# Float32 turns of row blocks, and identity products in the first attention, in an eight-core transformer block kernel

## The chip, the cores and the metric

The kernel runs on all 8 NeuronCores of one Trainium2 chip. Each core computes one of the 8 batch elements and exchanges nothing with the others; all start together. The metric is the time on the device, in microseconds, of the slowest core. A core has TensorE (matrix products out of SBUF into PSUM), VectorE, ScalarE and GpSimd (which can't reach PSUM), and DMA queues; SyncE only starts DMAs here. The engines run their own instruction streams in order and wait for each other on semaphores.

## The reference, cut to what matters

```
x = x + tanh(g_xattn[0]) * L0_xattn(layernorm(x), ctx, ctx)          # 32 query heads of 16, 8 key heads
x = x + tanh(g_ffn[0])   * L0_ffn(layernorm(x), router, 8 experts, out_w)   # all experts, top 2 of 8 weighted
x = x + tanh(g_xattn[1]) * L1_xattn(layernorm(x), ctx, Wq, Wkv, Wout)  # 16 causal heads of 32
x = x + tanh(g_ffn[1])   * L1_ffn(layernorm(x), w_gate_up, w_down)   # silu(gate) * up, 2048 wide
```

One core has x of 256 x 512 and ctx of 256 x 128, in float32. The first feed-forward computes all eight 512 x 512 experts with GELU, weights each row's two best, sums, and multiplies the sum by out_w.

## The kernel before, in words

Everything is computed to nearly float32 precision out of 16-bit products: a float32 matrix is held as a high half (rounded to f16 after a scale) and a low half (the rest, in f16), and a product is three f16 products, high x high, low x high and high x low (PRODUCTS). The 256 rows are two row blocks of 128 (st = 0, 1), and a 128 x 512 PSUM bank holds one product of a row block.

**Weights** come in 47 halves of 512 KB through four staging slots (`stage`). ScalarE makes the high half (line 477), VectorE (778) or, for eight of them, GpSimd (391, 393) the low half. SPLITS says where in each engine's stream this stands.

**A turn** is what feeds a row block into a product: its rows must lie across partitions, so TensorE transposes it in four 128 x 128 pieces. In the kernel before, ScalarE writes the high half of the block into `rows` (533, `rows_high`), VectorE the low half (856 or 860, `rows_low`, `hid_low`), TensorE transposes eight f16 pieces into the bank `pT` (1351, `turn_rows`), and ScalarE copies high and low out (543, `turned_out`), raising `t_half` and `t_out`. There are 18 turns: six normalised blocks ("hid", k for the norms 2 to 7), two sums of experts ("mix"), two results of the second attention ("att") and eight pieces of the gated feed-forward ("h", st, m). Products whose first block is turned just ahead (`project_turned`) do the eight products on the high half first and the four on the low half last; others (experts, `down`) need both.

**One bank for all turns.** `pT` also takes the query turns of both attentions ("q1" before the maxima are known, "q2" with them). T_ORDER fixes the order, and `turn_bank` lets TensorE write only when the turn before it has been read (`t_out`). `pM` is a pair of banks for the products, in the order M_ORDER; `product_read` waits for the eviction of one of them.

**The first attention** runs in 16 units (two row blocks, eight key heads) through a loop of 18 steps (STEPS0). In step i TensorE does the first scores by key of unit i (into `pK`), the query turn q2 of unit i+1, which waits for VectorE's maxima (816, `row_max`), scores by row of unit i+2 (into `pR`), the second scores by key, the weighted values of unit i-2 (`weigh`, 1304) and the turn q1 of unit i+3. ScalarE takes exponentials twice (523 in f16, 526 in float32), GpSimd makes their low half (403), VectorE takes maxima and evicts. Steps 3 and 4 also hold K and V of the second attention (1341), steps 13 to 17 the first experts; the first mixed step of that kind is FIRST_EXPERT = 13. The second attention's units stand between other products in slots, written out by hand.

**The end** is the second feed-forward of row block 1: gate, up and down products in a row on TensorE, with five turns between them, and the last addition to x (946).

Gated pieces: `gated_a` is (tanh + 1) * gate into `sg` and `gated_b` the product with up into `h32`.

Of the kernel before, what the change touches and what calls it, by code (L numbers as in the profile page):

```python
# [18 lines left out]
P = 128  # L19
# [10 lines left out]
NE = 8  # L30
# [112 lines left out]
def build(nc, mem, a, out_d):  # L143
# [13 lines left out]
    ident = sb("ident", [P, P], F16)  # L157
# [29 lines left out]
    rows = sb("rows", [P, 2, E], F16)  # L187
# [18 lines left out]
    th, sg, h32 = y[:, 0, :], y[:, 1, :], y[:, 2, :]  # L206
    sb("tenants", [P, 3 * 4096], F16)
    bias_raw, bias_hi = acc[:, 0, :], com[:, 0].rearrange("p k t -> p (k t)")
    o32 = oall1[:, :, 0:D1]
# [41 lines left out]
    rows_hi, rows_lo = sem("rows_hi"), sem("rows_lo")  # L251
# [20 lines left out]
    def rows_like(part, src):  # L272

        return rows[:, part] if len(src.shape) == 2 else rows[:, part].rearrange("p (h d) -> p h d", d=src.shape[2])
# [66 lines left out]
    with nc.Block() as block:  # L341
# [32 lines left out]
        def _(pool):  # L374
# [54 lines left out]
            pool.memset(bias_raw, 0.0).then_inc(bias_zero, 1)  # L429
            pool.wait_ge(wscale_ok, 1)  # L430
# [41 lines left out]
        def _(act):  # L472
# [55 lines left out]
            def rows_high(name, src, scale=1.0):  # L528

                k = ROWS_AT[name]  # L530
                if k >= 1:
                    act.wait_ge(t_done, T_AT[ROWS_ORDER[k - 1]] + 1)
                act.activation(rows_like(0, src), src, ACT.Copy, scale=scale).then_inc(rows_hi, 1)

            def hid_high(k):
                act.wait_ge(xn_ok, k + 1)
                rows_high(("hid", k), xn[:, norm_input(k), :], X_SCALE)

            def turned_out(name, dst):
                turned(name)  # L540
                src = pT[:, :].rearrange("p (a k t) -> p a k t", a=2, t=P)
                for part, ok in enumerate((t_half, t_out)):
                    act.activation(dst[:, part], src[:, part], ACT.Copy).then_inc(ok, 1)  # L543

            def hid_out(k):
                turned_out(("hid", k), hid[:, norm_input(k)])
# [42 lines left out]
            def mix_high(st):  # L589
                act.wait_ge(acc_ok, NE * (st + 1))  # L590
                rows_high(("mix", st), acc[:, st, :])

            def att_high(st):
                act.wait_ge(o32_ok, st + 1)
                rows_high(("att", st), o32)

# [6 lines left out]

            def h_high(st, m):
# [18 lines left out]
            for i in range(STEPS0):  # L623
# [26 lines left out]
                if i == FIRST_EXPERT - 2:  # L650
                    hid_high(2)
# [967 lines left out]
```

## Time and profile before

| | us |
|---|---|
| three timed runs | 267.09, 275.46, 275.61 (median 275.46) |
| the profiled execution, on the device | 263.89 |
| its span, first to last instruction, on the slowest core (core 4) | 262.1 |
| spans of the eight cores | 259.1 to 262.1 |
| busy on core 4: TensorE products | 214.0 |
| VectorE | 186.2 |
| ScalarE | 159.8 |
| GpSimd | 102.4 |

The profile and the trace are of one execution; times in them count from the core's first instruction. "PEclk" is the clock that TensorE was granted, as a share of 2.4 GHz: 0.50 is 1.2 GHz. A row "idle before <- releaser" tells how long the engine had stood still and which instruction ended that. Products overlap in their pipeline, so the duration of one (379 ns for 512 columns) is longer than the distance to the next; the chain's pieces are distances.

### The profile page before, as it was taken

What the parts mean: (1) busy time and instruction counts of PE and PEld (TensorE: products, weight loads), DVE (VectorE), ACT (ScalarE), POOL (GpSimd) and SP (SyncE); (2) the same over time, 40 slices, a digit from 0 to 9 for tenths busy, and PEclk for the clock granted to TensorE, in tenths of its full rate; (3) what the DMA queues carried; (4) which work ended last, traced back from release to release, by engine and by line L of the source; (5) the groups of instructions that cost most, each with busy time, mean ns of one, the idle gap of its engine ahead of it and who ended that gap; (6) DMA issues with size and microseconds to landing.
All of it is one profiled execution on the core that took longest, in us unless ns stands there. A gap on an engine that the chain in (4) does not pass through costs nothing.

```text
span 262.1 us, 4574 instructions; the slowest of 8 cores (259.1 to 262.1 us)
## 1 busy us (share of the span) xinstructions
PE 214.0 (82%) x1748; PEld 120.4 (46%) x1748; DVE 186.2 (71%) x308; ACT 159.8 (61%) x267; POOL 102.4 (39%) x91
## 2 busy tenths in 40 slices
PE   2476796896799965969968898897968889999995
PEld 2344454665565422434436543443646544444441
DVE  5566879988699799585967986899887576134231
ACT  2559779975868933445666977596737763233220
POOL 2316735886337673241672610038834600000000
PEclk9858657557599996899979999999979999999999
DMA  5920422420054502740664470438444000100001
GB/s 133 291 75 3 161 83 81 163 81 3 0 163 160 163 0 58 267 159 1 174 221 167 146 247 9 158 106 235 144 171 153 3 1 3 40 0 3 0 0 40
DMA packets 9357, 26.63 MB, mean 102 GB/s; under 512 B 2406, under 2 KB 2662, under 8 KB 9336
## 3 DMA queue, kind: packets, MB, share of 16 engines
q1 hardware_dynamic: 8904, 26.31, 31.6%
q8 instruction: 14, 0.23, 0.3%
q10 hardware_dynamic: 432, 0.04, 0.1%
q14 instruction: 7, 0.06, 0.1%
HBM read 25.82 MB, written 0.52 MB: 101 GB/s over the span
## 4 chain that ended last, share of the span: by engine, by line
PE 43%; DVE 29%; ACT 16%; issue 7%; POOL 2%; DMA 2%; SPq 0%; ACTq 0%; DVEq 0%; POOLq 0%
PE pM L1330 18%; PE pO L1330 8%; DVE qst L816 5%; DVE w_big L778 5%; ACT w_big L477 4%; DVE acc L931 3%; ACT p L526 3%; PE pM L1320 3%; PE pT L1236 3%; ACT p_hi L523 3%; PE pT L1351 2%; PE pR L1248 2%; PE pM L1341 2%; DVE rows L856 2%; DVE bn L761 2%
## 5 line engine op out<-in xcount | busy, mean ns | idle before, releaser
L1330 PE MATMUL pM<-w_big,hid 128*128 128x512 f16 x360 | 90.2, 395 | 0.9 <-ACT y L559 0.4
L403 POOL TENSOR_TENSOR p_lo<-p,p_hi 128x512 f16<-128x512 f32 x44 | 56.2, 1288 | 44.9 <-ACT p L526 44.6
L1330 PEld LDWEIGHTS pM<-w_big,hid 128*128 128x128 f16 x360 | 34.2, 101 | 38.8 <-issue 5.5
L778 DVE SCALAR_TENSOR_TENSOR w_big<-stage,w_big 128x1024 f16<-128x1024 f32 x27 | 39.6, 1480 | 2.3 <-ACT w_big L477 2.1
L1236 PE MATMUL pT<-ident,qst 128*128 128x128 f16 x128 | 18.0, 252 | 22.7 <-DVE qT L795 9.9
L477 ACT ACTIVATE w_big<-stage 128x1024 f16<-128x1024 f32 x32 | 33.3, 1066 | 3.3 <-DMA stage<-in_weights 3.3
L523 ACT ACTIVATE p_hi<-pK 128x512 f16<-128x512 f32 x44 | 27.0, 614 | 10.5 <-PE pK L1269 4.7
L816 DVE TENSOR_REDUCE qst<-pR 128x2 f16<-128x512 f32 (+1 forms) x48 | 29.2, 645 | 5.5 <-PE pR L1256 2.7
L526 ACT ACTIVATE p<-pK 128x512 f32<-128x512 f32 x44 | 27.3, 620 | 0.0
L391 POOL TENSOR_TENSOR stage<-stage,wscale 128x1024 f32<-128x1024 f32 x8 | 17.3, 2164 | 24.7 <-ACT w_out L477 9.7
L1236 PEld LDWEIGHTS pT<-ident,qst 128*128 128x128 f16 x128 | 9.6, 106 | 33.3 <-DVE qst L816 16.7
L379 POOL TENSOR_TENSOR rstd<-mean_var,minus_half 128x1 f32<-128x1 f32 x8 | 4.8, 599 | 47.7 <-DVE mean_var L765 47.7
L1351 PE MATMUL pT<-ident,rows 128*128 128x128 f16 x144 | 11.9, 229 | 9.3 <-DVE rows L860 5.7
L1304 PE MATMUL pO<-vst,p_hi 128*128 128x17 f16 (+1 forms) x352 | 17.5, 175 | 1.8 <-DVE oall L826 1.5
L931 DVE SCALAR_TENSOR_TENSOR acc<-y,gate,acc 128x512 f32<-128x512 f32 x14 | 16.5, 1182 | 3.3 <-ACT y L559 2.6
L1304 PEld LDWEIGHTS pO<-vst,p_hi 128*128 128x128 f16 x352 | 16.5, 99 | 4.4 <-issue 2.5
L1248 PE MATMUL pR<-kT,qT 112*128 112x256 f16 x64 | 17.3, 373 | 1.4 <-DVE qT L795 1.4
L543 ACT ACTIVATE hT<-pT 128x512 f16<-128x512 f16 x16 | 8.8, 611 | 14.0 <-PE pT L1351 14.0
L1269 PE MATMUL pK<-qT,kT 128*128 128x256 f16 x64 | 16.9, 359 | 0.0
L1351 PEld LDWEIGHTS pT<-ident,rows 128*128 128x128 f16 x144 | 9.5, 102 | 15.0 <-DVE rows L860 7.2
L1304 PE MATMUL pO<-vst,p_lo 128*128 128x17 f16 (+1 forms) x176 | 15.9, 174 | 0.0
L962 DVE SCALAR_TENSOR_TENSOR y<-y,pM 128x512 f32<-128x512 f32 x8 | 5.5, 683 | 14.4 <-ACT y L602 14.4
(163 smaller groups left out, 375.4 us busy)
## 6 DMA issues: line engine op xcount, KB each, us to landing
stage<-in_weights SPq DMA_DIRECT2D x47, 512.0 KB, 4.1
x<-in_x SPq DMA_DIRECT2D x2, 256.0 KB, 5.2
out<-x SPq DMA_DIRECT2D x2, 256.0 KB, 2.0
sel<-in_sel SPq DMA_DIRECT2D x1, 320.0 KB, 10.3
ctx<-in_ctx SPq DMA_DIRECT2D x1, 128.0 KB, 2.3
ident<-in_ident ACTq DMA_DIRECT2D x1, 32.0 KB, 2.4
big_ident<-in_big_ident SPq DMA_DIRECT2D x1, 32.0 KB, 8.7
mask_row<-in_mask_row SPq DMA_DIRECT2D x1, 32.0 KB, 8.4
```

The lines of the kernel that those rows point to most:

```text
L403: pool.tensor_tensor(p_lo[:, u % P_SLOTS], p32[:, u % RAW_SLOTS], p_hi[:, u % P_SLOTS], ALU.subtract).then_inc(plo_ok, 1)
L477: act.activation(weight_half(n, 0), stage[:, n % W_SLOTS], ACT.Copy, scale=W_SCALE).then_inc(w_hi_ok, 1)
L523: act.activation(p_hi[:, u % P_SLOTS], pK[u % 2][:, :], ACT.Exp, scale=scale)
L526: act.activation(p32[:, u % RAW_SLOTS], pK[u % 2][:, :], ACT.Exp, scale=scale).then_inc(exp_done, 1)
L778: dve.scalar_tensor_tensor(weight_half(n, 1), stage[:, n % W_SLOTS], W_SCALE, weight_half(n, 0), ALU.mult, ALU.subtract).then_inc(w_ok[n % ...
L816: dve.tensor_reduce(shift, pR[r][:, :, 0:width], AX.X, ALU.max, negate=True).then_inc(max_ok, 1)
L931: dve.scalar_tensor_tensor(acc[:, st], y[:, u % Y_SLOTS], scalar, acc[:, st], ALU.mult, ALU.add).then_inc(acc_ok, 1)
L1236: ins = pe.transpose(to[:, k * P:(k + 1) * P], src, ident[:, :])
L1248: ins = pe.matmul(pR[r][:, j, :], qT1[0:EXTRA0, n % 2, j, :], kT0[0:EXTRA0, r, g, :], start=True, stop=True)
L1304: ins = pe.matmul(pO[:, width * h:width * (h + 1)], weights, values[:, q], start=(c == 0 and i == 0), stop=(c == len(us) - 1 and i == len( ...
L1330: ins = pe.matmul(to[:, 0:w.shape[-1]], cols[:, p, k, :], w[:, q, k, :], start=(first and k == 0 and i == 0), stop=(last and k == KC - 1 a ...
L1351: ins = pe.transpose(to[:, (part * KC + k) * P:(part * KC + k + 1) * P], rows[:, part, k * P:(k + 1) * P], ident[:, :])
```

## The change

Two edits in one.

**Turns in float32.** TensorE transposes the float32 block itself: four pieces instead of eight, into the same bank, now read as float32 (`pT32`, which shares the bank of `pT`). A float32 identity `ident32` is made by GpSimd at the start. ScalarE writes the high half straight out of PSUM into its place (`turned_out`, one instruction, `t_half`), and VectorE subtracts it from PSUM for the low half (`turned_low`, `t_out`). `rows` and the high halves out of SBUF are gone. The calls of `hid_low`, `com_low` and `h_low` in VectorE's stream stand later than their counterparts, since they now follow the turn. The attention's result gets a buffer of its own (`att32`), and `h32` gets two.

**Identity products.** `spin` multiplies the identity by itself, 512 columns wide, into a PSUM bank that is free, and nothing reads the result: 12 of them ahead of the first attention's loop, into `pK`, and 19 in its steps 0 to 11, into the `pM` banks (`spin_beside`, which waits for the last eviction of that bank).

```diff
-    ident = sb("ident", [P, P], F16)
+    ident, ident32 = sb("ident", [P, P], F16), sb("ident32", [P, P], F32)
-    rows = sb("rows", [P, 2, E], F16)
+    att32 = sb("att32", [P, E], F32)
+        pT32 = ps("pT32", [P, E], F32, early)
...
-            def turned_out(name, dst):
+            def turned_out(name, dst, scale=1.0):
                 turned(name)
-                src = pT[:, :].rearrange("p (a k t) -> p a k t", a=2, t=P)
-                for part, ok in enumerate((t_half, t_out)):
-                    act.activation(dst[:, part], src[:, part], ACT.Copy).then_inc(ok, 1)
+                act.activation(dst[:, 0], turned32(), ACT.Copy, scale=scale).then_inc(t_half, 1)
...
+            def turned_low(name, dst, scale=1.0):
+
+                dve.wait_ge(t_half, ROWS_AT[name] + 1)
+                dve.scalar_tensor_tensor(dst[:, 1], turned32(), scale, dst[:, 0],
+                                         ALU.mult, ALU.subtract).then_inc(t_out, 1)
...
+            def spin(to, n=1):
+
+                for _ in range(n):
+                    pe.matmul(to[:, :], ident[:, :], ident[:, :].unsqueeze(1).to_broadcast([P, KC, P]), start=True, stop=True)
+
+            def spin_beside(name):
+                product_read(pe, name)
+                spin(pM[M_AT[name] % 2])
...
-                pe.wait_ge(rows_lo, ROWS_AT[name] + 1)
-                to = turn_bank(name)
-                for part in range(2):
-                    for k in range(KC):
-                        ins = pe.transpose(to[:, (part * KC + k) * P:(part * KC + k + 1) * P],
-                                           rows[:, part, k * P:(k + 1) * P], ident[:, :])
...
+                turn_bank(name)
+                for k in range(KC):
+                    ins = pe.transpose(pT32[:, k * P:(k + 1) * P], source[:, k * P:(k + 1) * P], ident32[:, :])
                 ins.then_inc(t_done, 1)
...
+            spin(pK[0], 6)
             q_turn("q1", 0)
+            spin(pK[1], 2)
...
             keys0(3)
+            spin(pK[0], 3)
             q_turn("q2", 0)
+            spin(pK[1], 1)
...
+            spin_at = [("keys0", 2), ("keys0", 3), ("ctx",), ("ctx",), ("k", 1)] + [("v", 1)] * (FIRST_EXPERT - 6)
             for i in range(STEPS0):
                 if i < UNITS0:
                     scores_by_key(i, 0)
+                if i < len(spin_at):
+                    spin_beside(spin_at[i])
...
                 if i + 3 < UNITS0:
                     q_turn("q1", i + 3)
+                if 5 <= i < len(spin_at):
+                    spin_beside(("v", 0))
```

TensorE's stream from the turned keys to the first scores, before (`kst` are the keys, `qst` the queries):

```order
L1197 MATMUL pMT0<-ident,kst0 128x128 x8
L1197 MATMUL pMT1<-ident,kst0 128x128 x8
L1236 MATMUL pT<-ident,qst 128x128 [waits t_out,qlo_ok]
L1236 MATMUL pT<-ident,qst 128x128
L1248 MATMUL pR0<-kT0,qT1 128x256 [waits t_out,m0_out]
```

and after:

```order
L1164 MATMUL pMT0<-ident,kst0 128x128 x8
L1164 MATMUL pMT1<-ident,kst0 128x128 x8
L1189 MATMUL pK0<-ident 128x512 x6
L1212 MATMUL pT<-ident,qst 128x128 [waits t_out,qlo_ok]
L1212 MATMUL pT<-ident,qst 128x128
L1189 MATMUL pK1<-ident 128x512 x2
L1224 MATMUL pR0<-kT0,qT1 128x256 [waits t_out,m0_out]
```

Six and two identity products have come between; nothing has changed places. VectorE's stream around the sum of the experts of row block 0 (`acc`), before:

```order
L931 SCALAR_TENSOR_TENSOR acc<-y,gate,acc 128x512 [waits acc_ok,m0_out]
L856 TENSOR_TENSOR rows<-acc,rows 128x512 [waits rows_hi]
L891 TENSOR_SCALAR logit<-pM 128x8 [waits m_done]
L873 TENSOR_REDUCE best<-logit 128x1 [waits m1_out]
L878 TENSOR_TENSOR first<-logit,best 128x8 [waits gate_chain]
```

and after, from the row in which the low half is made:

```order
L867 TENSOR_TENSOR best<-best 128x1 [waits gate_chain]
L818 SCALAR_TENSOR_TENSOR com<-pT,com 128x512 [waits t_half]
L845 TENSOR_TENSOR second<-rest,best 128x8 [waits gate_chain]
```

The low half has moved behind the first nine operations on the gates of row block 1. VectorE's stream behind the seventh norm (row block 0, ahead of the second attention's queries of block 1), before:

```order
L860 SCALAR_TENSOR_TENSOR rows<-xn,rows 128x512 [waits rows_hi]
L972 SCALAR_TENSOR_TENSOR y<-pM,y 128x512 [waits m_done,m0_out]
L778 SCALAR_TENSOR_TENSOR w_big<-stage,w_big 128x1024 [waits w_hi_ok] x3
L856 TENSOR_TENSOR rows<-y,rows 128x512 [waits rows_hi]
L962 SCALAR_TENSOR_TENSOR y<-y,pM 128x512 [waits th_ok]
```

and after:

```order
L942 SCALAR_TENSOR_TENSOR y<-pM,y 128x512 [waits m_done,m0_out]
L818 SCALAR_TENSOR_TENSOR hid<-pT,hid 128x512 [waits t_half]
L737 SCALAR_TENSOR_TENSOR w_big<-stage,w_big 128x1024 [waits w_hi_ok] x3
L932 SCALAR_TENSOR_TENSOR y<-y,pM 128x512 [waits th_ok,m1_out]
```

The subtraction still stands ahead of the three weight splits, but waits for the copy of the turned block now; the one on the gated block has left this place and follows the queries' own low half.

## Rows read from the trace of the kernel before

**Rows 1.** Cores: span, and mean clock granted to TensorE.
```profile
core 0: 259.6 us, clock 0.920
...
core 4: 262.1 us, clock 0.883
```
**Rows 2.** The page's chain that ended last, shares by engine.
```profile
PE 43%; DVE 29%; ACT 16%; issue 7%; POOL 2%; DMA 2%; SPq 0%; ACTq 0%; DVEq 0%; POOLq 0%
```
**Rows 3.** Stretches, core 4: length, busy us (instructions) of each engine, PEclk, DMA share.
```profile
10.00:22.00 12.00, 8.08 (x51) 5.58 (x52) 7.36 (x21) 7.52 (x14) 4.94 (x9) 0.57 0.39 118
22.00:42.00 20.00, 14.88 (x162) 9.53 (x159) 15.83 (x29) 16.94 (x33) 11.15 (x14) 0.74 0.25 82
42.00:58.00 16.00, 13.61 (x161) 9.85 (x162) 14.57 (x29) 14.36 (x29) 12.59 (x10) 0.50 0.39 131
...
210.00:260.00 50.00, 47.89 (x274) 23.01 (x270) 19.36 (x29) 16.68 (x28) 0.55 (x1) 1.00 0.02 6
```
**Rows 4.** Timeline, TensorE at the start, with idle time before.
```profile
10.24 0.27 PE L1236 MATMUL pT<-ident,qst 128*128 128x128 f16 x2 [2.51 <-DVE qst L790]
...
11.87 1.01 PE L1248 MATMUL pR<-kT,qT 112*128 112x256 f16 x4 [1.35 <-DVE qT L795]
...
14.67 0.39 PE L1236 MATMUL pT<-ident,qst 128*128 128x128 f16 x2 [0.73 <-DVE qst L816]
```
**Rows 5.** The chain in order of time: start, us, what.
```profile
15.07 0.85 PE pR L1248 x4
...
18.11 0.43 PE pR L1248 x2
...
29.59 2.56 PE pM L1341 x6
...
70.72 2.35 PE pM L1330 x6
...
254.43 0.45 PE pT L1351 x8
```
**Rows 6.** Lines on core 0: ns min/median/max, first and last start.
```profile
L1341 PE MATMUL pM<-w_kv,cxT x12: 379/379/634, 29.4 to 35.6; 128*128 128x512 f16 x12
...
L844 DVE TENSOR_TENSOR x<-x,oall x2: 1241/1872/2504, 57.1 to 87.9; 128x512 f32<-128x512 f32 x2
```
**Rows 7.** The same lines on core 4.
```profile
L1341 PE MATMUL pM<-w_kv,cxT x12: 631/632/634, 29.4 to 37.4; 128*128 128x512 f16 x12
...
L844 DVE TENSOR_TENSOR x<-x,oall x2: 1241/1872/2504, 59.2 to 91.1; 128x512 f32<-128x512 f32 x2
```
**Rows 8.** Timeline, steps 3 and 4, core 4.
```profile
32.38 0.42 PE L1236 MATMUL pT<-ident,qst 128*128 128x128 f16 x2
...
32.88 0.69 DVE L951 SCALAR_TENSOR_TENSOR w_big<-pM,w_big 128x512 f16<-128x512 f32 x1
```
**Rows 9.** Groups by line and form: busy us, mean ns, idle before.
```profile
L1351 PEld LDWEIGHTS pT<-ident,rows 128*128 128x128 f16 x144 | 9.5, 102 | 15.0 <-DVE rows L860 7.2 <-DVE rows L856 4.5 <-issue 1.0
...
L543 ACT ACTIVATE hid<-pT 128x512 f16<-128x512 f16 x12 | 6.5, 592 | 7.1 <-PE pT L1351 7.1
...
L582 ACT ACTIVATE w_big<-pM 128x512 f16<-128x512 f32 x2 | 1.2, 597 | 1.5 <-PE pM L1341 1.5
```
**Rows 10.** Timeline, fourth norm to first mix.
```profile
100.11 0.68 DVE L860 SCALAR_TENSOR_TENSOR rows<-xn,rows 128x512 f16<-128x512 f32 x1
...
112.60 0.63 ACT L533 ACTIVATE rows<-acc 128x512 f16<-128x512 f32 x1 [1.73 <-DVE acc L931]
113.27 1.83 DVE L856 TENSOR_TENSOR rows<-acc,rows 128x512 f16<-128x512 f32 x1 [0.70 <-ACT rows L533]
...
116.51 1.67 PE L1320 MATMUL pM<-w_out,com 128*128 128x512 f16 x7
```
**Rows 11.** Timeline, weight halves and splits behind the seventh norm.
```profile
170.47 3.88 ACT L477 ACTIVATE w_big<-stage 128x1024 f16<-128x1024 f32 x4
...
172.10 3.49 DVE L778 SCALAR_TENSOR_TENSOR w_big<-stage,w_big 128x1024 f16<-128x1024 f32 x3
```

More of the change, by code:

```diff
@@ L270, in bank, with turned32 @@
         return pM[M_AT[name] % 2]
-    def rows_like(part, src):
-        return rows[:, part] if len(src.shape) == 2 else rows[:, part].rearrange("p (h d) -> p h d", d=src.shape[2])
+    def turned32():
+        return pT32[:, :].rearrange("p (k t) -> p k t", t=P)
     def product_read(engine, name):
@@ L747, in _ @@
                 gate_tanh(1, m)
-                h_high(1, m)
-                h_out(1, m)
+                if m >= 1:
+                    h_out(1, m - 1)
+            h_out(1, FM - 1)
         @block.vector
@@ L1074, in _ @@
             accumulate(0, 7)
-            rows_low(("mix", 0), acc[:, 0, :])
             gates_a(1)
+            com_low(("mix", 0))
             gates_b(1)
@@ L1101, in _ @@
             divide1(0)
-            rows_low(("att", 0), o32)
             accumulate(1, 4)
             accumulate(1, 5)
+            com_low(("att", 0))
             accumulate(1, 6)
             accumulate(1, 7)
-            rows_low(("mix", 1), acc[:, 1, :])
             update(("out", 0))
             statistics(5)
+            com_low(("mix", 1))
             normalise(5)
+            splits("expert", 1, 6)
             hid_low(5)
-            splits("expert", 1, 6)
             splits("expert", 1, 7)
@@ L1124, in _ @@
             q1_low(1)
+            h_low(0, 0)
             gated_b(0, 1)
@@ L1160, in _ @@
             for m in range(FM):
-                gated(1, m)
-                h_low(1, m)
+                gated_a(1, m)
+                if m >= 1:
+                    h_low(1, m - 1)
+                gated_b(1, m)
+            h_low(1, FM - 1)
             last_update(1)
@@ L1345, in turn_rows @@
             def turn_rows(name):
-                pe.wait_ge(rows_lo, ROWS_AT[name] + 1)
-                to = turn_bank(name)
-                for part in range(2):
-                    for k in range(KC):
-                        ins = pe.transpose(to[:, (part * KC + k) * P:(part * KC + k + 1) * P],
-                                           rows[:, part, k * P:(k + 1) * P], ident[:, :])
+                kind = name[0]
+                if ROWS_AT[name] == 0:
+                    pe.wait_ge(ident32_ok, 1)
+                if kind == "hid":
+                    pe.wait_ge(xn_ok, name[1] + 1)
+                    source = xn[:, norm_input(name[1]), :]
+                elif kind == "mix":
+                    pe.wait_ge(acc_ok, NE * (name[1] + 1))
+                    source = acc[:, name[1], :]
+                elif kind == "att":
+                    pe.wait_ge(o32_ok, name[1] + 1)
+                    source = att32[:, :]
+                else:
+                    product_read(pe, ("up", name[1], name[2]))
+                    source = h32[(FM * name[1] + name[2]) % 2]
+                turn_bank(name)
+                for k in range(KC):
+                    ins = pe.transpose(pT32[:, k * P:(k + 1) * P], source[:, k * P:(k + 1) * P], ident32[:, :])
                 ins.then_inc(t_done, 1)
```

97 lines of the change are left out of this document (31 added, 66 removed).

## The prediction

> **What bounds the kernel now.** I read the cores first. They end between 259.1 and 262.1 us, and core 4, the slowest, has the lowest mean clock, 0.883 against 0.920 on core 0 [rows 1]. The eight cores don't exchange anything, so the slowest sets the time. The chain that ended last is 43% TensorE, 29% VectorE and 16% ScalarE [rows 2]: no engine bounds the whole, stages do. The table of stretches shows three kinds [rows 3]. From 10 to 58 us (most of the first attention) the granted clock means 0.50 to 0.74, so TensorE is mostly at 1.2 GHz, and VectorE and ScalarE are each busy for 79 to 91% of 22 to 58. From about 70 to 210 the three engines hand over to each other, with ten turns of row blocks between them. From 210 to the end TensorE is busy 47.89 of 50 us at 2.4 GHz, and nothing else matters. Of the clock I trust the durations more than the column: core 4 made K and V at 632 ns a product and core 0 at 379 [rows 6, 7].
>
> **The identity products: what they cost.** There are 31, each a 128x512 product, 12 before the loop over units and 19 in its steps 0 to 11. At 1.2 GHz six such products in a row take 2.56 us [rows 5], 0.43 each, and at 2.4 GHz half of it, 0.21. The first six (2.56 us) go where TensorE idled 2.51 us for VectorE before the first query turn [rows 4]: nothing. The two behind it (0.4 to 0.9) stand in the idle 1.35 us ahead of the first scores: nothing. The next three (0.64 or 1.28) meet an idle 0.73 [rows 4]: 0 to 0.5 us. The last one stands on the path: 0.2 to 0.4. In a step, the product stands ahead of the second query turn, which waits for VectorE's maxima anyway. Two bring a wait with them: the product of step 4 waits until VectorE has read the K product, at 33.57, while the turn behind it started at 32.38 [rows 8], and that of step 5 does the same for V. Behind them queue the next query turn, the scores by row and the second scores by key. ScalarE is then at the weights and the first exponentials of the step, so I put 0.3 us on each of these, at most 1.2 (33.57 minus 32.38).
>
> **What they may give.** If the clock is at 2.4 GHz from the first scores on, each streaming piece of the chain halves. To 21.7 us these are 1.01, 0.85 and five like the 0.43, together 4.0 [rows 4, 5]: minus 2.0. K and V: two pieces of 2.56 [rows 5]: minus 2.6. At 70.7 us the second half of the first expert takes 2.35 [rows 5], and I put the turned keys and scores ahead of it at as much again: minus 2.3. Between 42 and 58 VectorE carries the chain, so 0.6 there. Full price: 7.5 us. How much of that reaches the end can be read from two cores that differ by luck: core 0 made K and V at 379 ns a product (median), core 4 at 632; both began them at 29.4; core 0 started its first addition to x at 57.1, core 4 at 59.2, and they end 2.5 us apart [rows 1, 6, 7]. What half the K and V products gained reached the end nearly whole. I take 80% of 7.5, less 0.9 for the costs above: 5.1 if the clock holds all the way. In 22 to 42 us it was up for about half the time (mean 0.74 [rows 3]), from 42 to 58 never, and one or two short products a step are all that is added there; so I forecast that it holds for most but not all of the stage: **minus 4.0 us**. Bounds: minus 7.5, and plus 1.5 if it never rises.
>
> **The turns in float32: what goes.** Eighteen turns. On ScalarE each loses the high half from SBUF (0.63 [rows 10]) and one of two copies out of PSUM (0.59 [rows 9]), and the remaining copy reads float32 from PSUM, which has 0.60 in the evictions of K [rows 9]. Eighteen times 0.63 + 0.59 is 22 us of ScalarE's 160. VectorE keeps 18 subtractions; they now read PSUM, for which the trace has 0.69 (float32 PSUM and an f16 tensor in [rows 8]), against 0.68 from SBUF [rows 10]. In the first mix the SBUF form took 1.83 [rows 10], with GpSimd at work beside it; no subtraction that reads PSUM was stretched like this. From a finished row block to the first product on it the old way is high 0.63, low 0.69, turn, copy 0.55; the new one turn, copy 0.60. So 1.3 us leaves each turn that is waited for. The low half comes 0.7 later than before relative to the high one, and the products on it come after eight others (1.7 us), or for the experts and the down products after the whole turn.
>
> **The turn itself** is the unknown: no row shows a float32 product on TensorE. Eight f16 transposes take 0.45 us at 2.4 GHz (the one at 254.43 [rows 5]), 0.056 each. Lower bound: four at the same price, 0.22. Upper bound: each float32 one made of four passes, sixteen times 0.056 is 0.9; with the weights of each pass loaded in the open (0.10 each by the row of weight loads [rows 9]) 2.5. I take 0.45, as twice the bytes for half the count, nearest to the row. The Trainium skill speaks on both sides: "FP8 and Floating Point Precision", under TensorE Precision Notes, has true FP32 as four passes through the array, while "TensorE: Matmul & The Clock Gate", in its Terms, has a transpose mode four times faster for FP32. By the first the turn is at the 0.9, by the second at the 0.22; no run here shows either yet.
>
> **Where it falls on the path.** (1) Third norm, 64 us: high and low left the stretch between the normalised block and the turn, but VectorE now stops in its queue for turn and copy, with the key copies, two weight splits and the next maxima behind it: minus 0.8. (2) Fourth norm, 100 us: the subtraction of 0.68 stood ahead of the weight split that the seventh expert waited for [rows 10], and it has moved behind: minus 0.6. (3) First mix: the block is finished at 112.6, the mix started at 116.51 [rows 10]. Now: turn 0.45, copy 0.60, handoffs 0.15 and three products 0.65 that were in the way before too: 114.3. VectorE does its nine small gate operations (0.2 each) ahead of the low half, which is then at 115.2, and the mix asks for it at 116.0. Minus 2.2. (4) From 120 to 157 VectorE and the weights carry it: nothing more, nothing back. The first attention block in it was turned only when TensorE came free: nothing. (5) Fifth to seventh turn, 159 to 175: VectorE keeps the same work and gates the second mix's addition: minus 0.5. The seventh norm turns against us: its subtraction stands ahead of VectorE's three weight splits (3.49) and now waits for ScalarE's copy, behind four weight halves (3.88 us [rows 11]). That delays these splits by up to 2.6 us, but 2.0 us of an old subtraction leave the same queue ahead of the queries: 0 net, plus 1 at worst. (6) Second half attention: minus 0.8 from a lighter ScalarE. (7) Tail: seven turns stand wholly on TensorE's path, at equal price: 0; minus 1.6 at 0.22, plus 3.2 at 0.9. The last one now ends in copy and subtraction, 1.3 us against six products of 1.29 that hide it: plus 0.1. Sum: 0.8 + 0.6 + 2.2 + 0.5 + 0.8 - 0.1, **minus 4.8 us**; bounds minus 8 and plus 1 without the unknown turn.
>
> **Sum.** 263.9 us of the profiled execution (span 262.1) minus 4.0 minus 4.8 is 255.1, a ratio of 0.967. The three timed runs lie at 267.09, 275.46 and 275.61: their median is 11.6 us above the profiled execution of the same kernel. I apply the ratio to the median: 275.46 x 0.967 = 266.4 us.
>
> **Rivals.** In terms of the profiled execution:
> A, forecast: both halves work, 252 to 258.
> B, the turn at four passes (0.9): 0.45 more in the tail seven times and some 1.5 us elsewhere, 260; within 2%. For it: no row of a float32 product; against: none either, so its chance comes from the distance to my value alone. It is what the page on precision would give.
> C, the clock doesn't hold: the identity products are 31 more things to do, and the slow stretches remain. Then plus 0.5 to 1.5 instead of minus 4: 260. For it: between 42 and 58 us the clock stayed at 1.2 GHz while TensorE was busy 85% of the time [rows 3].
> D, slower: the turn's weight loads don't overlap and it takes more than 1.7 us. From there seven turns in the tail eat the whole 8.8. At 2.5 us: plus 14 in the tail and 6 elsewhere, minus 8.8: 275.
> E, both better than priced: clock high throughout and a turn of 0.22: 250.
>
> **How the numbers follow.** A 0.45, E 0.12, B 0.13, C 0.18, D 0.12. A and E are faster by over 2%, which is about what a measurement of this kernel can tell from no change, and I put a little of B and C there as well: faster 0.60, within 2% 0.28, slower 0.12. The range must hold A, E and most of B and C, and the runs of one kernel alone reach from 263.9 to 275.6: the low end is A's 252 at the profiled level, the high end B and C at the median's (0.985 x 275.46 = 271) and a little more: 252 to 275.
>
> **What would show it.** Right: four-transpose turns of about 0.45 us; no subtraction near 1.8 us; the mix's first product 1.7 us behind the last accumulation; a granted clock near 1.00 from 12 to 70 us, K and V at 379 ns a product; cores within 2 us of each other; the tail as long as before, 49 us. Wrong: turns of 0.9 or more, slices of the first attention still at 0.5, or VectorE idle at 170 us for ScalarE's copy longer than 3 us with the queries' turn later than before.

## The result, and the profile after

The changed kernel takes 257.59 us (median of 6 runs, 256.51 to 259.07). Against the kernel before, measured beside it, the ratio is 0.970, with a 95% interval of 0.966 to 0.974. The forecast ratio was 0.967. The forecast time of 266.4 us was 8.8 too high: it put that ratio on 275.46 us, a median of three runs, while 15 of the 17 executions of the kernel before that were measured beside e1 took 264.0 to 267.8; from the profiled execution's 263.9 the same ratio gives 255.1. In some executions the cores of one die run at a lower clock and end later: the ratios leave such executions out, and where too few others are left none is given.

The ratio came out, but its two terms did not. The experiments give the turns in float32 the whole gain, some 8 us where 4.8 were forecast, and the identity products nothing that can be told from zero (0.4% of the time at most), where 4.0 us were forecast.

The cores of the changed kernel (those that answer to [rows 1], and two more) lie 6.3 us apart, where within 2 had been forecast:

```profile
core 0: 257.2 us, clock 0.934
core 1: 252.4 us, clock 0.946
...
core 4: 250.9 us, clock 0.959
core 5: 255.4 us, clock 0.947
```

The chain of the changed kernel's page, which answers to [rows 2]. VectorE has more of it than before and ScalarE less, and a transfer has 4%:

```profile
PE 40%; DVE 36%; ACT 11%; issue 5%; DMA 4%; POOL 2%; ACTq 0%; DVEq 0%
```

The stretches of core 4, which answer to [rows 3] (length, then busy us and instructions of TensorE, its weight loads, VectorE, ScalarE and GpSimd, then the granted clock). The clock in 42 to 58 us is 1.00, where it was 0.50; from 58 to 73 us, behind the last identity product (at 58.5 us), it is 0.77:

```profile
10.00:22.00 12.00, 7.30 (x65) 4.52 (x64) 8.66 (x21) 8.81 (x16) 6.12 (x11) 1.00 0.31 97
22.00:42.00 20.00, 14.09 (x186) 9.42 (x185) 17.47 (x30) 17.32 (x33) 11.25 (x13) 0.91 0.33 101
42.00:58.00 16.00, 11.39 (x189) 8.61 (x186) 15.31 (x29) 14.86 (x31) 13.83 (x10) 1.00 0.33 108
58.00:73.00 15.00, 12.59 (x150) 8.67 (x147) 12.82 (x30) 9.66 (x17) 8.58 (x9) 0.77 0.23 72
```

The last turn on the chain of core 0 of the changed kernel: four float32 transposes in 0.45 us, copy, subtraction, and the products behind them. In the f16 form eight transposes took the same 0.45 [rows 5]:

```profile
249.34 0.45 PE pT L1340 x4
249.79 0.02 issue
249.81 0.60 ACT hT L532
250.42 0.02 issue
250.44 0.70 DVE hT L818
```

The first mix on TensorE of core 0, which answers to [rows 10]. VectorE's last addition to the block ended at 113.72 us; the turn is at 114.04, the mix's first product at 115.37, 1.65 us behind the block, as forecast (1.7). Its last four products wait 0.33 us for VectorE's low half, which is there 3.8 us behind the block on each of the eight cores and not 2.6, as forecast: one of the small gate operations ahead of it took 1.7 us instead of 0.2:

```profile
114.04 0.60 PE L1340 MATMUL pT<-ident,acc 128*128 128x128 f32 x4
...
115.37 1.89 PE L1296 MATMUL pM<-w_out,com 128*128 128x512 f16 x8
117.59 1.04 PE L1296 MATMUL pM<-w_out,com 128*128 128x512 f16 x4 [0.33 <-DVE com L818]
```

To see where time goes or comes from, I read eight marks on every core of one profiled execution of each kernel: the starts of VectorE's eight additions to x (both halves of the first attention, then first mix, first attention output, second mix, second attention output, and the two last ones). These are the medians over the eight cores, in us:

| kernel | att 0 | att 1 | mix 0 | out 0 | mix 1 | out 1 | last 0 | last 1 |
|---|---|---|---|---|---|---|---|---|
| before | 58.5 | 89.1 | 118.3 | 159.8 | 166.5 | 217.7 | 225.1 | 258.0 |
| changed | 58.1 | 88.8 | 115.3 | 153.2 | 159.5 | 210.7 | 216.9 | 250.1 |
| turns only (e1) | 58.3 | 88.5 | 114.9 | 152.8 | 159.1 | 210.6 | 216.8 | 249.9 |
| products only (e2) | 57.0 | 88.4 | 116.6 | 158.5 | 165.1 | 215.9 | 223.3 | 256.2 |

### The profile page after: what moved, and what is told of

It reads as the page before. It is cut to its first block, busy times and chain, and to the rows that moved or that the text cites. A ratio compares the mean times of both kernels' runs of the same rounds, so it can differ in the third digit from the quotient of the medians.

```text
span 257.2 us, 4448 instructions; the slowest of 8 cores (250.9 to 257.2 us)
## 1 busy us (share of the span) xinstructions
PE 210.8 (82%) x1707; PEld 118.1 (46%) x1707; DVE 184.2 (72%) x308; ACT 141.6 (55%) x231; POOL 105.1 (41%) x92
## 4 chain that ended last, share of the span: by engine, by line
PE 40%; DVE 36%; ACT 11%; issue 5%; DMA 4%; POOL 2%; ACTq 0%; DVEq 0%
PE pM L1306 17%; DVE w_big L737 8%; PE pO L1306 8%; DVE qst L775 6%; PE pM L1296 5%; DMA g_raw<-in_g_ffn 4%; ACT w_big L479 3%; PE pT L1340 2%; ACT p L528 2%; DVE acc L898 2%; ACT p_hi L525 2%; DVE w_out L737 2%; DVE qT L754 2%; PE pO L1280 2%; PE pR L1224 2%
## 5 line engine op out<-in xcount | busy, mean ns | idle before, releaser
L403 POOL TENSOR_TENSOR p_lo<-p,p_hi 128x512 f16<-128x512 f32 x44 | 58.2, 1335 | 36.4 <-ACT p L528 36.3
L737 DVE SCALAR_TENSOR_TENSOR w_big<-stage,w_big 128x1024 f16<-128x1024 f32 x27 | 40.4, 1508 | 1.6 <-ACT w_big L479 1.6
L1212 PE MATMUL pT<-ident,qst 128*128 128x128 f16 x128 | 15.8, 227 | 19.6 <-DVE qT L754 10.2
L1212 PEld LDWEIGHTS pT<-ident,qst 128*128 128x128 f16 x128 | 8.9, 99 | 29.0 <-DVE qst L775 16.0
L583 ACT ACTIVATE y<-pM 128x512 f32<-128x512 f32 x8 | 4.8, 606 | 21.7 <-PE pM L1306 17.0
L898 DVE SCALAR_TENSOR_TENSOR acc<-y,gate,acc 128x512 f32<-128x512 f32 x14 | 14.3, 1018 | 2.4 <-ACT y L548 2.0
L548 ACT ACTIVATE y<-pM 128x512 f32<-128x512 f32 x11 | 6.5, 593 | 13.9 <-PE pM L1362 7.9
L1280 PEld LDWEIGHTS pO<-vst,p_lo 128*128 128x128 f16 x176 | 14.0, 97 | 0.3
L1224 PE MATMUL pR<-kT,qT 112*128 112x256 f16 x64 | 13.6, 304 | 0.4 <-DVE qT L754 0.4
L1245 PE MATMUL pK<-qT,kT 128*128 128x256 f16 x64 | 13.5, 295 | 0.0
```

The source lines that it names most:

```text
L403: pool.tensor_tensor(p_lo[:, u % P_SLOTS], p32[:, u % RAW_SLOTS], p_hi[:, u % P_SLOTS], ALU.subtract).then_inc(plo_ok, 1)
L737: dve.scalar_tensor_tensor(weight_half(n, 1), stage[:, n % W_SLOTS], W_SCALE, weight_half(n, 0), ALU.mult, ALU.subtract).then_inc(w_ok[n % ...
L898: dve.scalar_tensor_tensor(acc[:, st], y[:, u % Y_SLOTS], scalar, acc[:, st], ALU.mult, ALU.add).then_inc(acc_ok, 1)
L1212: ins = pe.transpose(to[:, k * P:(k + 1) * P], src, ident[:, :])
L1224: ins = pe.matmul(pR[r][:, j, :], qT1[0:EXTRA0, n % 2, j, :], kT0[0:EXTRA0, r, g, :], start=True, stop=True)
L1280: ins = pe.matmul(pO[:, width * h:width * (h + 1)], weights, values[:, q], start=(c == 0 and i == 0), stop=(c == len(us) - 1 and i == len( ...
```

## First question: which half pays?

**e1** is the changed kernel without identity products (all four calls ahead of the loop and both in it are gone):

```
-            spin(pK[0], 6)
...
-                if i < len(spin_at):
-                    spin_beside(spin_at[i])
```

> The changed kernel without any of its 31 identity products; the turns in float32 stay. Theory (both halves pay, about evenly, as the prediction's sum has it: turns minus 4.8 us, products minus 4.0): about 0.982 of the kernel before. Rival 1 (the whole gain of 3% comes from the turns, the products are only more work): 0.97 or a little under, as the whole change. Rival 2 (the whole gain comes from the clock that the products hold up): 1.00. The granted clock from 22 to 58 us should fall back towards 0.5 to 0.75 on most cores, and K and V products to 630 ns on some of them.

Measured: 256.98 us, ratio 0.967 (0.961 to 0.972), the same as the whole change. Rival 1 it is. The clock fell back as expected; the time did not notice.

**e2** is the kernel before with those 31 products and the turns in f16:

```
+            spin(pK[0], 6)
             q_turn("q1", 0)
...
+                if i < len(spin_at):
+                    spin_beside(spin_at[i])
```

> The kernel before with the 31 identity products at the same places; turns stay in f16. Theory: 4.0 us off, 0.985 of the kernel before. Rival 1 (all from the turns): 1.00 to 1.005. Rival 2 (all from the clock): 0.97. In the trace the stretch from 42 to 58 us should have a clock near 1.00, as in the changed kernel.

Measured: 266.01 us, ratio 1.000 (0.997 to 1.004): rival 1 again. Yet the products did what they are there for. Core 4 of e2, to be held against [rows 3] of the same core:

```profile
22.00:42.00 20.00, 13.27 (x194) 9.57 (x194) 18.08 (x32) 18.48 (x35) 11.53 (x14) 1.00 0.32 107
42.00:58.00 16.00, 13.14 (x195) 9.81 (x195) 15.29 (x28) 15.04 (x30) 13.48 (x10) 0.89 0.30 101
```

At a clock of 1.00 TensorE is busy 13.27 of 20 us, VectorE 18.08 and ScalarE 18.48. The two are the ones that are full there. From 42 to 58 us the clock went from 0.50 to 0.89 and VectorE's work in the stretch only from 14.57 to 15.29 us. The chain of work that ended last, followed back on that core, says the same: of core 4's 36 us from 22 to 58 TensorE has 11.2 before and 0.5 in e2, VectorE 12.3 and 30.3. It went through the K products for 2.56 us before [rows 5]; in e2 it stays on VectorE at that place:

```profile
29.38 1.22 DVE qst L788
...
30.80 0.60 DVE w_big L951
```

So what TensorE gains becomes idle time of TensorE, and it is not the products' own time that eats the gain: they are hardly on the chain. Taken over all runs compared the median core of e2 ends at 261.0 us against 261.4 of the kernel before (all its executions of this case), the slowest at 264.1 against 263.9.

**e3** keeps the 12 products ahead of the loop, **e4** the 19 in it:

```
 e3:                                      e4:
-                if i < len(spin_at):     -            spin(pK[0], 6)
-                    spin_beside(...)     -            spin(pK[1], 2)  (and 3, 1)
```

> The changed kernel with only the 12 identity products ahead of the loop over units; the 19 in its steps are left out. If the ones ahead of the loop raise the clock and the real work then holds it, this is as fast as the whole change, 0.970. If the ones in the steps are what holds it, it lies near the kernel with the turns alone (0.982 by the prediction's sum), with the clock of 22 to 58 us low again.

> The changed kernel with only the 19 identity products in steps 0 to 11; the 12 ahead of the loop are left out. If those in the steps carry the gain: 0.970 to 0.973, the start to 22 us as slow as in the kernel before (about 1 us later at the first query units), and the clock of 42 to 58 us near 1.00. If they don't: 0.982, as with the turns alone.

Measured: e3 257.11 us, 0.968 (0.963 to 0.973); e4 257.67 us, 0.970 (0.966 to 0.975). Neither can be told from e1. In e4 the clock from 22 to 58 us was 0.89 to 1.00 on all eight cores, and the first attention's mark stood at 58.8 us against 58.3 in e1, where it was 0.50 to 0.91. In the marks the products ahead of the loop look worth 0.8 us (57.5 in e3) and those in it cost 0.5; one execution each can't settle sizes like these.

**e5** takes out the two products that brought waits (steps 4 and 5):

```
-                if i < len(spin_at):
+                if i < len(spin_at) and i not in (4, 5):
```

> The changed kernel without the two identity products that bring a wait of their own (the one of step 4, behind VectorE's reading of the K product, and the first one of step 5, behind its reading of V). The runs so far say that the products raise the clock and give no time. Theory W (the two waits, 1.6 to 2.8 us of TensorE each in the traces, eat what the clock gives): 1 to 2 us faster than the changed kernel, 0.963 to 0.966 of the kernel before. Theory V (TensorE's speed does not matter there, since VectorE and ScalarE are busy 95% of 22 to 52 us, so neither the clock nor those waits reach the end): the same as the changed kernel and the one without products, 0.967 to 0.970.

Measured: 257.9 us, 0.968 (0.962 to 0.975). Theory V. The waits were real and longer than the 0.3 us each of the prediction. Core 4 of the changed kernel, from 22 to 58 us (us in total, times, longest):

```profile
PE pM L1189 <- DVE w_big L918: 2.6, 1, 2.6
...
PE pM L1189 <- DVE vst L918: 1.0, 1, 1.0
```

Neither they nor what they cost the next turns reached the end.

## Second question: what does a turn cost, and where?

**e6** makes every turn twice, on the kernel of e1:

```
-                for k in range(KC):
+                for k in [k for _ in range(2) for k in range(KC)]:
                     ins = pe.transpose(pT32[:, k * P:(k + 1) * P], ...)
```

> The kernel with the turns in float32 and no identity products, every one of the 18 turns of row blocks made twice over into the same bank, so 0.44 us more of TensorE each at 2.4 GHz. If, as predicted, only the seven turns of the tail stand wholly on TensorE's path and about six of the others partly: 3.1 us in the tail and 1 to 2 us ahead of it, so 0.982 to 0.986 of the kernel before (against 0.967 with single turns). A rival in which every one of the eighteen stands on the path: plus 7.9 us, 0.997. One in which none does: 0.967.

Measured: 0.988 (0.982 to 0.994). Its median core ends at 257.05 us over the runs compared, e1's at 253.05: plus 4.0. On the chain of core 2 the last turn now shows

```profile
246.52 0.89 PE pT L1340 x8
```

and from the first of the last two additions to the second it is 34.9 us on core 0 (220.03 to 254.89) against 33.1 in e1 (216.74 to 249.86): four turns, 1.7 us, the same on every core. The two turns ahead of them cost 0.87 us on every core, and the second attention's last turn 0.44. The price of 0.45 and "seven turns stand wholly on TensorE's path" hold; about 1 us is left for the other eleven. In the marks it lies between the first attention output and the second mix (7.17 us against 6.29, two turns) and in the stage ahead of that (38.4 against 37.9 on five cores, more on the others). The tail neither gained nor lost by the form of the turn.

## Third question: where do 3.6 us between 118 and 160 us come from?

From the table, before to e1, stage by stage: first attention minus 0.6 in all; to the first mix minus 2.8; **to the first attention output minus 3.6**; second mix minus 0.4; second attention plus 0.3; to the first last addition minus 1.2; rest plus 0.2. Sum minus 8.1. The prediction had "nothing" at the bold one. VectorE of core 1 before and GpSimd beside it, then VectorE and GpSimd of core 0 in e1, at the same work:

```profile
126.61 4.91 DVE L931 SCALAR_TENSOR_TENSOR acc<-y,gate,acc 128x512 f32<-128x512 f32 x2
...
126.11 2.34 POOL L391 TENSOR_TENSOR stage<-stage,wscale 128x1024 f32<-128x1024 f32 x1 [4.79 <-ACT w_wout L477]
128.52 2.45 POOL L393 TENSOR_TENSOR w_wout<-stage,w_wout 128x1024 f16<-128x1024 f32 x1
```
```profile
121.98 0.74 DVE L898 SCALAR_TENSOR_TENSOR acc<-y,gate,acc 128x512 f32<-128x512 f32 x1
122.64 0.68 DVE L818 SCALAR_TENSOR_TENSOR hid<-pT,hid 128x512 f16<-128x512 f32 x1
123.25 1.78 DVE L898 SCALAR_TENSOR_TENSOR acc<-y,gate,acc 128x512 f32<-128x512 f32 x1
...
122.18 2.30 POOL L391 TENSOR_TENSOR stage<-stage,wscale 128x1024 f32<-128x1024 f32 x1 [4.10 <-ACT w_wout L479]
```

Before, both additions take 2.4 us on each of the eight cores, and each ends 0.5 to 0.6 us after one of GpSimd's two instructions does (those end at 128.45 and 130.97). In e1 the first addition starts just ahead of GpSimd and takes 0.74; the subtraction behind it reads PSUM and takes its 0.68 with GpSimd at work; only the second addition waits. The Trainium skill, "SBUF — State Buffer", section "SBUF: two separate sides", says that VectorE with two SBUF inputs and a GpSimd instruction that reads SBUF exclude each other for a whole instruction, whichever starts first. The rows agree: an addition (y and the accumulator) has two such inputs, the new subtraction one.

**e7** tests that on the kernel before, with its f16 turns:

```
-    POOL_LO = {14, 16, 18, 22, 24, 36, 38, 40}
+    POOL_LO = {14, 16, 18, 24, 36, 38, 40}
```

> The kernel before, with the low half of one weight (the second half of the attention output projection, split around 126 us) made by VectorE and not by GpSimd. In the kernel before, both additions of expert outputs at 126.6 us took 2.4 us on every core while GpSimd worked on that weight, against 0.74 alone; with the turns in float32 they met it differently and took 0.74 and 1.78. Theory S (VectorE is slowed by GpSimd's work beside it, and that is where 2.3 of the 3.6 us between the first mix and the first attention output came from): VectorE pays 1.2 us for the split and gets back up to 3.3, so the addition to x at 159.8 comes 0.5 to 2 us earlier and the ratio is 0.993 to 0.998. Rival (the long additions have another cause): they stay at 2.4 us and the kernel is 1.2 us slower, 1.005.

Measured: 263.98 us, 0.989 (0.984 to 0.994). On all eight cores the two additions take 0.74 us. Core 1:

```profile
125.47 0.74 DVE L931 SCALAR_TENSOR_TENSOR acc<-y,gate,acc 128x512 f32<-128x512 f32 x1
126.14 1.22 DVE L778 SCALAR_TENSOR_TENSOR w_wout<-stage,w_wout 128x1024 f16<-128x1024 f32 x1
127.27 0.74 DVE L931 SCALAR_TENSOR_TENSOR acc<-y,gate,acc 128x512 f32<-128x512 f32 x1
```

The stage from first mix to first attention output is 39.0 us by the medians, before 41.5. One more split of 1.2 us on VectorE made the kernel faster. So theory S is shown. Nor did the weight come in time only now: TensorE first reads it at 156 us on core 0, 26 us after GpSimd had finished it. The turn's removed steps moved VectorE's additions against GpSimd's instructions, and that is the larger part of the 3.6 us, but how much of it is less sharp. By the rows it is 2.3 (two additions of 2.40 became 0.74 and 1.78). By the stages it is 1.6: with that half on VectorE in both forms (39.0 here, 37.0 in e10 below, whose late gates leave this stage as it was), 2.0 us of the difference stay. Of these, 0.7 is the high half of the fifth norm's turn, which VectorE waited for (0.70 before the subtraction at 122.60 on core 1), and 0.3 lies between the second attention's result and the addition to x (6.62 us before, 6.33 in e1, on every core). The prediction had both under its point 4, at nothing. The remaining 0.3 to 1.0 was not pursued.

## Fourth question: what else is there to be had?

**e8** moves the wait for four gate scalars out of the start, and VectorE's scalings of them with it (base: e1):

```
-            act.wait_ge(gates_in, 32)
-            act.activation(tanh_g[:, :], g_raw[:, :], ACT.Tanh).then_inc(gates_ok, 1)
             act.wait_ge(q0_const, 1)
             q0_high(0)
...
+                if i == 1:
+                    act.wait_ge(gates_in, 32)
+                    act.activation(tanh_g[:, :], g_raw[:, :], ACT.Tanh).then_inc(gates_ok, 1)
```

The reason stands in the changed kernel's ScalarE, core 0 and then core 4:

```profile
11.55 0.21 ACT L593 ACTIVATE tanh_g<-g_raw 128x4 f32<-128x4 f32 x1 [7.57 <-DMA g_raw<-in_g_ffn]
11.66 0.61 ACT L495 ACTIVATE qst<-xn 128x512 f16<-128x512 f32 x1
...
7.62 0.20 ACT L593 ACTIVATE tanh_g<-g_raw 128x4 f32<-128x4 f32 x1 [3.95 <-DMA g_raw<-in_g_ffn]
```

> The kernel with the turns in float32 and no identity products, with ScalarE's wait for the four gate scalars and their tanh moved from ahead of the first query block to step 1 of the loop, and VectorE's three scalings of them to step 2. In the traces so far ScalarE stands 4.0 to 7.6 us for that small transfer ahead of its first query work, and on the slowest core of the changed kernel that came 3.4 us later than on the fastest. Theory: the start gets 0 to 1 us earlier on most cores and 3 us on the worst, so the slowest core gains 1 to 2 us: 0.960 to 0.964 against 0.967. Rival (x and the keys land as late as the gates, or the slack of 22 to 58 us swallows it): 0.967.

Measured: 256.04 us, 0.963 (0.956 to 0.971). Over the runs compared the slowest core ends at 254.4 against 255.2 in e1: in the right direction and within the noise of 4 and 5 runs. That transfer explains the spread of the cores in part: it had landed 3.9 us later on core 0 of the changed kernel than on core 4, and core 0 made its first exponentials 4.7 us behind core 4 (19.93 and 15.22) and ended 6.3 us behind it. With the wait moved, the cores of e8 still lie 4.3 to 5.1 us apart.

**e9** and **e10**, on the base of e8, ask how far the finding of e7 carries:

```
 e9:   POOL_LO = set()
 e10:  POOL_LO = {14, 16, 18, 24, 36, 38, 40}
```

> The kernel with the turns in float32, no identity products and the late gates, and with all eight low weight halves that GpSimd makes given to VectorE. Theory S (GpSimd's work beside it slows VectorE's SBUF work more than it takes off it): VectorE pays 8 times 1.21 us, 9.7, and gets back what stretches its other splits (27 at a mean of 1.48 instead of 1.21: 7.3 us), its additions (14 at 1.02 instead of 0.74: 3.8 us), less the part of that which GpSimd's low halves of the probabilities cause; GpSimd itself takes 2 + 2.5 us for a half that VectorE makes in 1.2. Net between minus 2 and plus 3 us, 0.955 to 0.975; at 0.955 to 0.962 moving work to GpSimd was a loss on the whole. Rival (only halves that meet f32 additions are worth moving): 0.968 or above, slower than the late gates alone (0.963).

> The same base (turns in float32, no identity products, late gates) with only the one half of around 124 us given to VectorE, the edit that gained 1.1% on the kernel before. There two additions of 2.4 us became 0.74. Here the two took 0.74 and 1.78, so only 1.04 is to be had for the 1.21 us paid: 0 to plus 0.5 us, 0.963 to 0.965. If it gains 1% here as well, the reason given for it (what VectorE does beside GpSimd's work) is not the whole of it.

Measured: e9 scattered from 251.0 to 262.7 us and gives no ratio; its profiled execution took 251.02 us, 0.946 of the 265.2 us that the kernel before took on the same chip (mean of five runs). That is below the range of either theory, but one execution. Nearly all of that lies in one stage: from the second half of the first attention to the first mix 20.3 us by the medians, against 26.1 in e8. e10: 257.33 us, 0.969 (0.964 to 0.974); its stage from first mix to first attention output is 37.0 us against 37.9, but the whole can't be told from e8.

**e11** changes two orders in VectorE's queue (base e8):

```
+            com_low(("mix", 0))
             gates_a(1)
-            com_low(("mix", 0))
...
+            splits("mix", 1)
             hid_low(6)
-            splits("mix", 1)
```

> The same base with two orders in VectorE's queue changed: the low half of the first mix's turn ahead of the nine gate operations, and the low half of the seventh norm's turn behind the two or three weight splits it stood ahead of. The stages tell the two apart. First: between the second addition of the first attention and the first mix's addition (26.1 us at the median core with late gates) 0.5 to 1 us less, as the mix asks for its low half later than it is there now only by a little. Second: the splits come 1.6 us earlier, as in the kernel before, and the stage from the second mix's addition to the second output addition (51.2 us) 0 to 1 us shorter, if those splits set it; if the queries' low half does, it is longer by up to 3. Together 0.958 to 0.963 against 0.963.

Measured: 252.9 us, 0.952 (0.946 to 0.958), better than expected. The first order gives nothing: 26.1 us in its stage, as in e8. The second is worth 3.5: second mix to second attention output 47.7 us, against 51.2 in e8 and 51.2 before. VectorE of core 4 in e8, then in e11 (the seventh norm's low half is the row with hid<-pT,hid):

```profile
162.25 0.69 DVE L819 SCALAR_TENSOR_TENSOR hid<-pT,hid 128x512 f16<-128x512 f32 x1 [1.84 <-ACT hid L532]
162.86 5.83 DVE L738 SCALAR_TENSOR_TENSOR w_big<-stage,w_big 128x1024 f16<-128x1024 f32 x3
168.62 0.68 DVE L933 SCALAR_TENSOR_TENSOR y<-y,pM 128x512 f32<-128x512 f32 x1
```
```profile
163.03 5.18 DVE L738 SCALAR_TENSOR_TENSOR w_big<-stage,w_big 128x1024 f16<-128x1024 f32 x3
168.13 0.68 DVE L819 SCALAR_TENSOR_TENSOR hid<-pT,hid 128x512 f16<-128x512 f32 x1
168.73 0.67 DVE L933 SCALAR_TENSOR_TENSOR y<-y,pM 128x512 f32<-128x512 f32 x1
```

and the groups of TensorE's products on the same cores from 158 to 182 us, with the idle time ahead of them:

```profile
L1308 PE MATMUL pM<-w_big,hid 128*128 128x512 f16 x50 | 13.5, 416 | 3.5 <-DVE y L933 3.4
```
```profile
L1308 PE MATMUL pM<-w_big,hid 128*128 128x512 f16 x60 | 14.3, 379 | 0.1
L1298 PE MATMUL pM<-w_q,hid 128*128 128x512 f16 x12 | 2.9, 380 | 1.6 <-DVE hid L819 1.6
```

VectorE stood 1.84 us for ScalarE's copy with three splits and the gating behind it, and TensorE stood 3.4 us for the gating. With the order changed, 1.6 us of that is left, at the queries.

**e12** puts together what paid: e8, the second order of e11, and GpSimd's halves 14, 16, 18 (expert 6, expert 7 and the out projection, second halves) and 22 given to VectorE:

```
-    POOL_LO = {14, 16, 18, 22, 24, 36, 38, 40}
+    POOL_LO = {24, 36, 38, 40}
```

> The steps that paid, put together: turns in float32, no identity products, late gates, the low half of the seventh norm's turn behind the weight splits, and four of GpSimd's eight low weight halves (the seventh to ninth expert halves of its list around 85 to 110 us, and the one at 124) given to VectorE, the other four left. By the stages of the runs before, at the median core: first attention to 87.2 us as with late gates; to the first mix's addition 20.3 us (measured with no halves on GpSimd) instead of 26.1; to the first output addition 37.0 (one half less) instead of 37.9; the second attention's stage 47.7 (the new order) instead of 51.2; the tail the same. Together 10.2 us less than with the late gates alone: about 246 us, 0.925 of the kernel before. Rival (the stages do not add, because weights then arrive late or VectorE's delay of four splits is paid elsewhere): 0.935 to 0.945.

Measured: **245.78 us** (245.2 to 246.0), 0.927 (0.922 to 0.931). Its marks are 57.5, 87.3, 107.6, 145.0, 151.3, 198.9, 205.1 and 238.3: stages of 20.3, 37.4, 6.3, 47.6 us, nearly as added up. VectorE of core 4, the changed kernel and then e12, at the addition of the second half, the normalisation, an expert's addition and a gate operation:

```profile
86.99 2.50 DVE L803 TENSOR_TENSOR x<-x,oall 128x512 f32<-128x512 f32 x1
...
91.48 2.11 DVE L729 TENSOR_SCALAR xn<-x,mean_var,rstd 128x512 f32<-128x512 f32 x1 [0.45 <-POOL rstd L379]
93.51 2.61 DVE L898 SCALAR_TENSOR_TENSOR acc<-y,gate,acc 128x512 f32<-128x512 f32 x1
...
106.24 1.66 DVE L898 SCALAR_TENSOR_TENSOR acc<-y,gate,acc 128x512 f32<-128x512 f32 x1 [0.64 <-ACT y L548]
...
108.21 1.71 DVE L845 TENSOR_TENSOR first<-logit,best 128x8 f32<-128x8 f32 x1
```
```profile
87.68 0.69 DVE L804 TENSOR_TENSOR x<-x,oall 128x512 f32<-128x512 f32 x1
...
90.36 0.72 DVE L730 TENSOR_SCALAR xn<-x,mean_var,rstd 128x512 f32<-128x512 f32 x1 [0.45 <-POOL rstd L379]
91.00 0.73 DVE L899 SCALAR_TENSOR_TENSOR acc<-y,gate,acc 128x512 f32<-128x512 f32 x1
...
102.77 0.75 DVE L899 SCALAR_TENSOR_TENSOR acc<-y,gate,acc 128x512 f32<-128x512 f32 x1
...
103.82 0.17 DVE L846 TENSOR_TENSOR first<-logit,best 128x8 f32<-128x8 f32 x1
```

These five rows go from 10.59 to 3.06 us, 7.5 less, for three splits of 1.2 us more. The stage is 20.3 us long on this core (87.68 to 107.96) where it was 26.1 (86.99 to 113.06). In neither of these traces does an engine of this core wait for a low half of GpSimd's in this stretch, so the weights coming sooner is not what shortened it.

## Why the prediction was right in its total, and wrong in two of its terms

- **Identity products, forecast minus 4.0, measured 0.** The costs were put at 0.9 in all, 0.3 for each wait; the waits came out at 2.6 and 1.0 us and reached the end as little as the gain did (e5). And "the clock holds for most but not all of the stage" is what the trace shows. The step that failed is "80% of 7.5": that what TensorE gains there reaches the end. It rested on two cores, 0 and 4, and the prediction's own numbers stood against it: VectorE and ScalarE busy for 79 to 91% of 22 to 58 us [rows 3]. A third and a fourth core would have warned too: before, core 5 had a clock of 0.50 from 42 to 58 us and made its first addition to x at 57.87, core 2 had 0.71 and made it at 59.27. In e2 the chain went over from TensorE to VectorE instead of getting shorter. Rival C was nearest in time for this half (plus 0.5 to 1.5) and had the wrong reason: the clock did rise.
- **Turns, forecast minus 4.8, measured minus 8.1** by the marks. Price of a turn: 0.45 forecast and measured. Subtractions from PSUM: 0.67 to 0.69, none stretched, as forecast. Places 1 to 3 (third and fourth norm, first mix): 3.6 forecast, 0.6 and 2.8 in the stages they lie in, 3.4 together. Place 4, from 120 to 157 us: this is the step that failed, "nothing" forecast and minus 3.6 measured, 1.6 to 2.3 of it for the reason e7 shows. The row was there ([rows 10], the subtraction of 1.83 us with GpSimd beside it); it was read as a matter of that one subtraction, and not asked of the additions around it. Places 5 and 6 were forecast at 1.3 us of gain, the seventh norm in between at 0 net, "plus 1 at worst". The stages from 160 to 218 us gave 0.1 together; e11 shows that the seventh norm's order alone holds back 3.5. Place 7: the tail's last stage plus 0.2 (forecast plus 0.1). The minus 1.2 in the stage ahead of it is mostly no gain there, for the mark at its start has moved: on every core of e1 that addition to x starts 1.14 us after its product ends (before 0.04), behind a weight split in VectorE's queue:

```profile
208.22 2.36 DVE L737 SCALAR_TENSOR_TENSOR kT<-stage,kT 128x1024 f16<-128x1024 f32 x2
210.49 0.75 DVE L907 SCALAR_TENSOR_TENSOR x<-pM,gscale,x 128x512 f32<-128x512 f32 x1
```

  TensorE takes 3.88 us from that product's start to its next turn in both, and 6.3 from there to the next addition. The gain lies ahead of the mark: from the start of the second attention's last turn to its product it was 2.44 us and is 1.73, since ScalarE's copy no longer stands behind three weight halves. The prediction had that turn at nothing, too. With the mark put right, the stages from 160 to 218 us gave 1.2 in e1, 0.7 of it at that turn.
- **Signs.** Turns, subtractions, the mix's start, and a tail without change came true; the low half behind the mix's turn came 1.2 us later than said. K and V at 379 ns and a clock near 1.00 throughout came true on some cores only, the cores within 2 us of each other on none of the runs. "Faster" was right for a reason that was half of the argument. The range of 252 to 275 us held near its low end, where the forecast stood before it was put on the higher median.

The two misses, plus 4.0 and minus 3.3, nearly cancel: that the ratio came out at 0.970 is luck. Without e1 and e2 the sum would have passed for understood.

## What to carry to other kernels

Before giving TensorE work to hold its clock up, look who is full in that stretch: with VectorE and ScalarE at 90% and more, the clock of core 4 went from 0.50 to 0.89 (42 to 58 us) and from 0.74 to 1.00 ahead of that, and no time came of it. Where GpSimd and VectorE both work from SBUF, ask what each GpSimd instruction blocks: work taken off VectorE made the kernel slower, and giving four halves back to it, at 1.2 us each, was the largest part of a gain of another 4% over the change. When a wait is moved in a queue, move what doesn't need it ahead of it.

## What the runs showed of the hardware

- Four float32 transposes of 128x128 take 0.44 to 0.45 us at 2.4 GHz, what eight f16 ones take; that is neither the 0.9 us that the prediction worked out from the Trainium skill, "FP8 and Floating Point Precision", TensorE Precision Notes, nor the 0.22 that it worked out from the Trainium skill, "TensorE: Matmul & The Clock Gate", Terms. The rows on core 0: 272 to 273 ns for one with its end modelled, 141 ns for its weight load:

```profile
L1340 PE MATMUL pT<-ident,y 128*128 128x128 f32 x32 | 4.8, 273 | 0.0
...
L1340 PEld LDWEIGHTS pT<-ident,y 128*128 128x128 f32 x32 | 3.9, 141 | 1.4
```

- Each kernel has 112 additions of expert outputs on the eight cores (two inputs in SBUF). Before, the 32 that overlap one of GpSimd's instructions on a weight half take 1.66 to 2.61 us, the other 80 take 0.73 to 0.75. In e12 none overlaps one, and all take 0.73 to 0.75.
- A VectorE operation on 128x8 elements took 1.71 us instead of 0.17 beside a GpSimd subtraction, and a normalisation 2.11 instead of 0.72. A subtraction with PSUM as one of its two tensors took 0.67 to 0.69 wherever it stood.
- The two transfers that bring four numbers per partition, issued before 2.3 us, had landed at 7.6 us on one core and at 11.5 on another core of the same execution.
